# Order of the first layer's setup and of the second attention's last items, in a two-layer kernel on eight cores

## The edit

Two parts of the list change, and one semaphore. In the first layer, the statistics of the other half's rows and of the context's rows are placed behind the own half's folded product, its normalisation and the product of the queries' weights with the keys (`query_keys`); the other half's normalisation and transposition move further back too. The context's rows get a semaphore of their own, so that the products of the transposed context no longer wait for them. One run of matmuls without a use has 4 instead of 6. In the second attention, item 4 is placed ahead of the other half's key rows, and behind the split's piece 7 come all items to 18, then `wo_first`, and only then piece 8.

```diff
-SPINS = [8, 3, 6, 2, 2, 6, 2, 20, 4, 2, 2, 3, 2]
+SPINS = [8, 3, 4, 2, 2, 6, 2, 20, 4, 2, 2, 3, 2]
...
 ORDER_TEXT = """
-    set.spin/0 own.x_stats set.fold_w set.fold_bias set.spin/1 own.x_norm set.ctx_stats other.x_stats own.x_turn own.fold
-    set.context_kv set.spin/2 own.n1_norm set.query_keys other.x_norm own.n1_turn other.x_turn set.context_v set.ctx_norm
-    own.scores own.centre set.ctx_turn own.exp other.fold set.value_out set.ctx_rows1 own.probs other.n1_norm set.value_add
+    set.spin/0 own.x_stats set.fold_w set.fold_bias set.spin/1 own.x_norm own.x_turn own.fold
+    set.context_kv set.spin/2 own.n1_norm set.query_keys other.x_stats set.ctx_stats own.n1_turn set.context_v other.x_norm
+    own.scores other.x_turn set.ctx_norm own.centre set.ctx_turn own.exp other.fold set.value_out set.ctx_rows1 own.probs other.n1_norm set.value_add
...
     set.spin/8 late.attn/0 other.out/7 other.moe_back late.attn/1 late.attn/2 other.lat_norm set.spin/9 late.attn/3
-    other.lat_turn set.split/0 other.k_rows other.k_high/0 other.k_low/0 other.k_high/1 late.attn/4 late.attn/5 other.k_norm other.k_low/1
+    other.lat_turn set.split/0 late.attn/4 other.k_rows other.k_high/0 other.k_low/0 other.k_high/1 late.attn/5 other.k_norm other.k_low/1
     other.v_rows late.attn/6 set.split/1 other.k_turn/0 other.k_turn/1 late.attn/7 set.split/2 late.attn/8 late.attn/9
     set.split/3 late.attn/10 late.attn/11 set.split/4 late.attn/12 set.split/5 late.attn/13 set.split/6 late.attn/14
-    set.split/7 late.attn/15 set.split/8 late.attn/16 late.attn/17
-    late.wo_first late.attn/18 late.wo set.spin/7 late.no_norm late.z_norm set.spin/10 late.z_turn
+    set.split/7 late.attn/15 late.attn/16 late.attn/17 late.attn/18
+    late.wo_first set.split/8 late.wo set.spin/7 late.no_norm late.z_norm set.spin/10 late.z_turn
...
-        sim_psum, exp_done, pv_done, group_psum, arow_ready, aT_psum, aT_ready, sig_ready = (sem(n) for n in (
-            "sim_psum", "exp_done", "pv_done", "group_psum", "arow_ready", "aT_psum", "aT_ready", "sig_ready"))
+        sim_psum, exp_done, pv_done, ctx_rows_in, arow_ready, aT_psum, aT_ready, sig_ready = (sem(n) for n in (
+            "sim_psum", "exp_done", "pv_done", "ctx_rows_in", "arow_ready", "aT_psum", "aT_ready", "sig_ready"))
...
                 elif name == "context_kv":
                     pe.wait_ge(slab_in[IN_A], 16)
-                    pe.wait_ge(ctx_in_sb, 32)
+                    pe.wait_ge(ctx_in_sb, 16)
...
             act.dma_start(ctxT[:, :], ctxT_in).then_inc(ctx_in_sb, 16)
-            act.dma_start(ctx_rows[:, :], ctx_in).then_inc(ctx_in_sb, 16)
+            act.dma_start(ctx_rows[:, :], ctx_in).then_inc(ctx_rows_in, 16)
...
                 elif name == "ctx_stats":
-                    dve.wait_ge(ctx_in_sb, 32)
+                    dve.wait_ge(ctx_rows_in, 16)
```

## The computation

```python
def layer0_attention(tgt, memory):                      # own rows x 32 context rows, 8 heads of 16
    q, k, v = split(tgt @ qkv_w.T + qkv_b, 3)
    attn = softmax(where(diagonal, scores, -inf))       # so attention of a row to itself: v
    sa = (attn @ v) @ sa_out_w.T + sa_out_b
    x = ln(tgt + sa, ln1_g, ln1_b)
    a = softmax(heads(x @ wq.T + bq) @ heads(memory @ wk.T + bk).T / sqrt(16))
    ca = (a @ heads(memory @ wv.T + bv)) @ mha_out_w.T + mha_out_b
    x = ln(x + ca, ln2_g, ln2_b)
    return ln(x + relu(x @ lin1_w.T + lin1_b) @ lin2_w.T + lin2_b, ln3_g, ln3_b)

x = x + layer0_attention(layernorm(x), ctx)
x = x + experts0(layernorm(x))                          # 8 experts, top 2
x = x + layer1_attention(ctx, layernorm(x), mask)       # queries from x, keys and values from ctx rows and x
x = x + experts1(x)                                     # 32 experts, top 6 out of 4 of 8 groups, one shared
```

## The kernel as it stood

| | |
|---|---|
| device time, median of 3 runs | 143.76 us (143.25 to 144.94) |
| the profiled execution: its own time, and span of its slowest core | 144.0 us, 142.2 us |
| spans of the eight cores | 140.2 to 142.2 us |
| granted TensorE clock, mean of each core | 1.000 |
| busy share: TensorE matmul, VectorE, ScalarE, GpSimd | 89%, 59%, 47%, 38% |
| first 27 us: TensorE, VectorE, ScalarE, GpSimd busy | 22.57, 16.39, 7.42, 12.53 us |
| 90 to 106 us: TensorE, VectorE, ScalarE, GpSimd busy | 15.48, 4.02, 11.21, 12.02 us |
| VectorE, context's statistics (L1066 to L1068) | 8.60 to 9.26 us |
| VectorE, other half's statistics (L1123 to L1133) | 9.19 to 10.14 us |
| VectorE, own folded rows' statistics (L1123 to L1133) | 10.04 to 11.02 us |
| VectorE, context keys with bias and heads (L1076, L1077) | 10.93 to 11.63 us |
| VectorE, from the other half's rows to the context's rows (L1138, L1076, L1077, L1082) | 12.48 to 13.97 us |
| TensorE, context keys' and values' products (L456, L457) | 8.71 to 9.32 us |
| GpSimd, pieces: L965 with L966, one piece | 0.62 + 1.16 us |

### One profiled run, no edit

One profiled execution on the slowest core, in us unless ns is written; L12 is line 12 of the kernel. 1 busy time (PEld: TensorE's weight loads), 2 busy tenths in 40 slices (PEclk: granted clock), 3 DMA queues, 4 the chain that ended last, 5 costly groups with the idle time before them and its releaser, 6 DMA issues.

```text
span 142.2 us, 2348 instructions; the slowest of 8 cores (140.2 to 142.2 us)
## 1 busy us (share of the span) xinstructions
PE 126.6 (89%) x827; PEld 92.0 (65%) x827; DVE 83.2 (59%) x282; ACT 66.5 (47%) x135; POOL 54.3 (38%) x80
## 2 busy tenths in 40 slices
PE   6986978998899979996999699999988978999993
PEld 2543745586589747554667388989985456688662
DVE  0458696698853988589826092122425659566651
ACT  2203350533351414487925588877746068733210
POOL 8525034913200111280642419786762307800000
DMA  4899999700000000000000000000000000000001
GB/s 97 167 326 334 345 358 238 283 1 0 0 0 5 0 0 2 0 2 2 0 5 0 0 0 5 0 0 0 5 0 0 0 0 0 5 0 2 0 2 37
DMA packets 2382, 7.89 MB, mean 55 GB/s; under 512 B 577, under 2 KB 1394, under 8 KB 1986
## 3 DMA queue, kind: packets, MB, share of 16 engines
q1 hardware_dynamic: 2032, 7.64, 16.9%
q10 hardware_dynamic: 338, 0.10, 0.3%
HBM read 7.61 MB, written 0.13 MB: 54 GB/s over the span
## 4 chain that ended last, share of the span: by engine, by line
PE 42%; DVE 26%; POOL 13%; ACT 6%; issue 6%; DMA 5%; ACTq 1%; DVEq 0%
POOL s_gbuf L966 6%; DMA s_ctx_rows<-ctx 5%; PE PS L730 4%; PE PS L596 4%; PE PS L444 4%; POOL s_gbuf L965 3%; DVE s_stat L1123 3%; PE PS L585 3%; PE PS L501 3%; PE PS L548 3%; PE PS L571 3%; PE PS L488 2%; DVE s_gbuf L1109 2%; POOL s_nnk L987 2%; DVE s_mv L1130 2%
## 5 line engine op out<-in xcount | busy, mean ns | idle before, releaser
L972 POOL TENSOR_TENSOR s_rstd<-s_ve,s_mhalf 128x2 f32<-128x2 f32 x14 | 9.9, 710 | 39.3 <-DVE s_ve L1133 39.1
L875 ACT ACTIVATE s_pr<-PS,s_shift,s_rnk 128x256 f32<-128x256 f32 x32 | 16.1, 560 | 5.9 <-PE PS L682 5.9
L444 PE MATMUL PS<-s_idle_src 128*128 128x512 f16 x62 | 17.1, 412 | 1.2 <-DVE s_idle_src L1036 1.2
L627 PEld LDWEIGHTS PS<-s_vt,s_pr 128*128 128x128 f32 x128 | 15.8, 191 | 1.7 <-issue 1.1
L627 PE MATMUL PS<-s_vt,s_pr 128*128 128x65 f32 x128 | 16.4, 271 | 0.0
L1109 DVE TENSOR_SCALAR s_gbuf<-s_gbuf 128x512 f16<-128x512 f32 (+1 forms) x9 | 4.1, 459 | 15.9 <-POOL s_gbuf L966 15.9
L1227 DVE SCALAR_TENSOR_TENSOR s_X<-PS,s_comb,s_X 128x128 f32<-128x128 f32 x32 | 9.6, 344 | 4.2 <-PE PS L585 4.1
L813 ACT ACTIVATE s_er<-PS,s_slab 128x256 f32<-128x256 f32 x16 | 7.5, 474 | 9.7 <-PE PS L571 9.7
L444 PEld LDWEIGHTS PS<-s_idle_src 128*128 128x128 f16 x62 | 6.3, 107 | 8.1 <-issue 2.8
L596 PE MATMUL PS<-s_slab,s_feat 128*128 128x512 f32 x20 | 9.6, 601 | 1.3 <-ACT s_feat L758 1.3
L987 POOL TENSOR_TENSOR s_nnk<-s_ssk,s_mhalf 128x8 f32<-128x8 f32 x4 | 6.6, 1660 | 9.6 <-DVE s_ssk L1251 9.4
(11 more groups left out here) (229 smaller groups left out, 277.7 us busy)
## 6 DMA issues: line engine op xcount, KB each, us to landing
s_gbuf<-slab SPq DMA_DIRECT2D x1, 2176.0 KB, 17.4
s_slab<-slab SPq DMA_DIRECT2D x1, 1360.0 KB, 20.5
s_slab<-slab SPq DMA_DIRECT2D x1, 1024.0 KB, 12.5
s_slab<-slab SPq DMA_DIRECT2D x1, 768.0 KB, 8.9
s_RW<-rows SPq DMA_DIRECT2D x1, 532.0 KB, 7.4
s_slab<-slab SPq DMA_DIRECT2D x1, 516.0 KB, 10.2
s_slab<-slab SPq DMA_DIRECT2D x1, 275.5 KB, 6.6
s_X<-x SPq DMA_DIRECT2D x2, 128.0 KB, 4.8
```

The source lines that it names most:

```text
L444: mm(to, idle_src[:, 0:P], idle_src[:, :], start=True, stop=True)
L627: last = mm(PV[g][t][:, h % HG * DV:(h % HG + 1) * DV], both(pr[:, n % SLOTS, :], j)[:, tile(t)], vt[:, 2 * kp + j, h, :], start=False, st ...
L875: last = nc.scalar.activation(both(pr[:, k % SLOTS, :], j), both(SIM[SIM_BANK[k]], j), ACT.Exp, bias=shift[:, :], scale=rnk[:, hf, t, hd:h ...
L972: g.tensor_tensor(rstd[:, s, :], ve[:, s, :], mhalf[:, 0:NT], ALU.pow).then_inc(rstd_ready[s], 1)
```

## Expected

The prediction took VectorE, by its order, as the limit where the change acts first. From 143.76 us it subtracted 1.45 (first layer) and 1.15 (attention's end), giving 141.2 us, range 140.4 to 142.5 us.

## On the chip

The edit saved 1.3% of the run time.

The kernel after took 142.03 us (median of 4 runs, 141.65 to 142.30), beside 143.54 us before (143.25 to 144.94): a ratio of 0.9868, 95% interval 0.9828 to 0.9908, so 0.9% to 1.7% less. The profiled execution of the kernel after took 142.30 us with a span of 140.5 us (before 144.0 and 142.2 us). Busy shares hardly moved: matmul 91%, VectorE 59%, ScalarE 47%, GpSimd 39%.

The account below looks back on a forecast made before the run.

Parts of the forecast that it names:

- faster by over 1%: Whole kernel: the case of a time more than 1% below before, given a chance of 0.77.
- The end's term: End of the second attention: value products go first, so the last transposes start near 106.0 instead of 107.19 us, -1.15 us.
- Item 4 ahead of the key rows: Second attention: fills TensorE's 1.35 us wait but buys little, as TensorE meets the first group's divided rows 1.3 us early.
- The first layer's term: First layer, VectorE: no idling for the context's rows before own rows; centring at 13.8 instead of 15.26 us, -1.45 us.
- the ways to the other side: Strongest: first-layer TensorE clock halves, about 144.5 us; a milder one beside it. Slower by over 1% had chance 0.05.
- The milder way: First layer: the other half's later start returns the first term of -1.45 us; no chance of its own given.

## Afterwards

### Why the prediction was right in its range and wrong in its first term

The change has two parts: in the first layer, VectorE's work on the own rows moved ahead of the other half's and the context's statistics; in the second attention, item 4 moved ahead of the other half's key rows, and at the end the last value products and the division moved ahead of the first output product and of piece 8 of the weight split. The prediction was 141.2 us in a range of 140.4 to 142.5 us. Measured were 142.03 us, at a ratio of 0.9868 (0.9828 to 0.9908). The range holds it, and faster by over 1% was the likeliest case; but it forecast a gain of 2.6 us, and the medians show 1.5 us, the ratio 1.9 us. That the time fell into the range is in part luck: the end of the attention gave more than was counted and the first layer less.

The main cause of the measured gain is the order of the attention's end. With that edit alone the kernel took 142.95 us beside 144.07 us (ratio 0.9917, 0.9887 to 0.9946), and from the other half's key rows to the transposition of the second layer's expert weights 40.49 us instead of 41.77 us. The division of the last rows was held twice by program order: on TensorE its value products stood behind the first output product, and on VectorE it stood behind piece 8, for which VectorE stood idle 2.05 us until GpSimd was through with piece 7. With the value products first and piece 8 left in place the kernel took 144.20 us beside 144.07 us, ratio 1.0004, and the division still started behind piece 8. Piece 8 behind the division, with the value products left in place, was not run; the rows of the kernel before give an estimate of 0.2 us for it, since the value products would have held the division almost as long.

- **The end's term, -1.15 us: mechanism right, size a little small.** The prediction had the value products go first, VectorE divide beside the output product, and piece 8 fit in behind. In the traces that is worth 1.3 us for this edit alone and 1.5 us together with item 4, on all cores alike.
- **Item 4 ahead of the key rows "buys little": right in what it is worth, and it missed a danger.** By itself it is worth at most 0.06 us on a core that keeps its clock. TensorE did come too early for the first group's divided rows, but by 0.56 us and not by 1.3 us. But alone it made the kernel 0.55% slower (0.31% to 0.8%): TensorE was idle 1.19 us instead of 0.56 us ahead of the last transposes, and on four of eight cores its granted clock then fell to half (0.57 on average over 4 us on the slowest), which cost 1.5 us. Together with the new order the second gap does not exist, and item 4 adds 0.2 us.
- **The first layer's term, -1.45 us: this step failed.** The prediction read it from core 6, where the context's rows landed latest, and said that "the dependent steps behind it carry it on". On that core the stage from the fold to VectorE's centring took 7.82 us before and takes 6.03 us after, so the wait was there and its price was not too high. (The weight slab, which the prediction let arrive at 8.68 us, had landed at 8.2 us there, 6.6 us after its issue at 1.6 us; the context's rows came last.) But the kernel did not get it. With this part alone the kernel took 144.08 us beside 144.07 us (0.999, 0.997 to 1.001). Two things were missed. First, what was removed differed between cores: that stage took 5.96 to 7.82 us before and 6.03 to 6.26 us after, and the part shortened the mean core by 0.6 us. Second, the dependent steps meet a time that is set by a transfer: VectorE's cut of b2 waits for a semaphore that also counts 256 KB of selector rows not needed before the second layer, and with the part alone seven of eight cores stood there, up to 1.70 us. The slowest core got nothing. With those rows on a semaphore of their own the same part gave 0.9927 (0.9891 to 0.9964); on the kernel before that semaphore alone gave 0.9996. So the shared wait took the part's gain away.
- **Of the ways to the other side, one occurred in part.** The clock did fall in some executions, though not with the loss that was priced, and in which layer is not shown. With the first layer's part alone, 6 of 10 executions had a core at a mean clock of 0.988, beside none of 26 of the kernel before (2 of 23 in a second series), and none of 11 once the selector wait was gone. The fewer matmuls without a use are not enough to cause it, since that last kernel has them too. The milder way, that the other half's later start returns the first term, did not show in the rows: the other half's fold starts 6.93 to 7.16 us behind the own half's in the kernel after, and 6.56 to 8.42 us in the kernel before.

What stays open: how much of the whole change's gain the first layer's part brings. The whole change has 0.9868, the end's order alone 0.9917, from different series and with intervals that overlap; item 4's 0.2 us is in that difference. In the profiled executions the other half's key rows start 0.46 us earlier on the mean core (78.72 against 79.18 us), and the mean core's whole span is 2.1 to 2.3 us shorter, of which 1.5 us lie behind the key rows; so the first layer's part seems to bring some 0.5 to 0.8 us of the mean core, an estimate across series.

### What to carry to other kernels

When engines take their work from one list, look for a step of one engine that waits for a slow partner and has urgent work queued behind it: moving the value products ahead together with piece 8 behind the division was worth 1.1 us, moving the value products alone nothing. By the rows the two orders held the division almost equally long, so read both engines before moving one. Before counting an early gain to the end, follow the dependent steps to the next wait on a transfer, whose time does not move, and see what else its semaphore counts. And on eight cores read the row in question on all of them: a wait seen on the slowest core of one execution is that core's luck as much as the kernel's. And filling one gap of TensorE can widen a later one until its clock falls.

### What the runs showed of the hardware

With item 4 alone moved ahead, TensorE had a gap of 0.55 to 0.58 us and, 5 us later, one of 1.18 to 1.19 us on every core; behind the second one the granted clock fell on four cores and stayed on the other four, in one and the same execution. The kernel before has 0.56 us in that place, and in the 49 executions of the two series only two show a core at 0.988; with item 4 alone all ten do. A gap almost as long did not do it alone: with the value products first and piece 8 left in place, TensorE had 1.02 to 1.07 us there on every core, without the gap 5 us earlier, and none of ten executions showed 0.988. Whether the earlier gap or the longer second one makes the difference was not separated.

The start differs between cores as well. The three matmuls of 512 columns between the fold's weights and the own rows' transposes took 0.82 us on five cores of the kernel after, 1.15 and 1.21 us on two, and 1.46 us on core 1, and the fold on that core starts about 2 us later than on core 2 (9.18 against 6.94 us), though the mean clock of both is shown as 1.000. These three matmuls make only 0.6 us of it; those between 4.2 and 9.2 us were longer as well, two of 128 columns 0.64 instead of 0.39 us, and the first weights were multiplied 0.5 us later. The Trainium skill ("TensorE: Matmul & The Clock Gate", Part 1) says that the number of matmuls that run slowly at a kernel's start varies between runs; the trace here shows such a difference between the cores of one execution. On a kernel of 142 us whose time is that of the slowest core, that matters: it is the likely difference, not shown for more than one execution, between the two groups of 142.1 to 142.6 and 143.7 to 144.1 us that the kernel with the selector wait gone showed.
